# All eight score products of the first half summed on VectorE, with keys (1,3) ahead of the first spread and the high output products first

**Trace summary.** How to read it: one execution, slowest core, us unless ns; L and a number is a source line. 1 busy time by engine, 2 the same in 40 slices (tenths; PEclk the granted TensorE clock), 3 DMA queues, 4 the chain that set the end, 5 groups by cost and what they waited for, 6 DMA issues and landing times.

```text
span 82.9 us, 1525 instructions; the slowest of 8 cores (82.3 to 82.9 us)
## 1 busy us (share of the span) xinstructions
PE 77.6 (94%) x543; PEld 69.5 (84%) x543; DVE 64.6 (78%) x100; ACT 43.4 (52%) x107; POOL 57.0 (69%) x64
## 2 busy tenths in 40 slices
PE   4987999999999999999999999999999999999930
PEld 4755889999999996999999999996788888887820
DVE  2063507785586699998999999999898999999860
ACT  6244369756764766795435854663240084565200
POOL 0000089999999899969799999999670279983000
PEclk9999999999999999999999999999999999999999
DMA  1969999998589995679893200000004992003225
GB/s 37 228 176 275 291 322 308 228 184 250 127 263 270 394 336 188 206 181 236 266 293 118 106 0 0 0 0 0 4 0 79 186 207 43 0 0 121 99 111 176
DMA packets 7447, 13.07 MB, mean 158 GB/s; under 512 B 912, under 2 KB 1296, under 8 KB 7440
## 3 DMA queue, kind: packets, MB, share of 16 engines
q1 hardware_dynamic: 6912, 11.93, 49.1%
q0 software_dynamic: 528, 1.05, 7.2%
HBM read 11.93 MB, written 1.05 MB: 157 GB/s over the span
## 4 chain that ended last, share of the span: by engine, by line
PE 81%; DMA 8%; SPq 2%; POOL 2%; DVE 1%; ACT 1%; issue 1%; DVEq 0%
PE ps_q L356 26%; PE ps_k L356 25%; DMA raw<-in_wk 8%; PE ps_k L459 4%; PE ps_k L454 4%; PE ps_k L455 4%; PE ps_o L417 3%; PE ps_o L454 3%; PE ps_q L454 2%; PE ps_o L455 2%; PE ps_o L459 2%; PE ps_q L455 2%; PE ps_q L459 2%; POOL wk_lo L821 2%; SPq L317 1%; PE ps_s L428 1%
## 5 line engine op out<-in xcount | busy, mean ns | idle before, releaser
L821 POOL TENSOR_TENSOR wk_lo<-raw,wk_hi 128x512 fp32r<-128x512 f32 x7 | 9.1, 1305 | 9.8 <-ACT wk_hi L523 9.8
L661 DVE SCALAR_TENSOR_TENSOR score_terms_apart<-ps_q,biases,keys 128x768 f32<-128x768 f32 x10 | 10.1, 1014 | 3.1 <-PE ps_q L356 1.9
L681 DVE SCALAR_TENSOR_TENSOR value_terms_apart<-keys,key_to_value,ps_s 128x768 f32<-128x768 f32 x12 | 11.9, 1006 | 0.2 <-PE ps_s L428 0.2
L547 ACT ACTIVATE keys<-ps_k,neg_cond_key 128x257 f32<-128x257 f32 (+1 forms) x16 | 7.7, 479 | 7.9 <-PE ps_k L356 7.9
L356 PE MATMUL ps_q<-x_hi,wq_hi 128*128 128x256 f32 x64 | 10.5, 284 | 0.4 <-ACT wq_hi L523 0.4
L356 PE MATMUL ps_k<-x_hi,wk_lo 128*128 128x258 f32 (+1 forms) x64 | 10.6, 285 | 0.4 <-DVE wk_lo L631 0.2
L356 PE MATMUL ps_k<-x_lo,wk_hi 128*128 128x258 f32 (+1 forms) x64 | 10.7, 285 | 0.0
L356 PE MATMUL ps_k<-x_hi,wk_hi 128*128 128x258 f32 (+1 forms) x64 | 10.7, 286 | 0.0
L356 PE MATMUL ps_q<-x_hi,wq_lo 128*128 128x256 f32 x64 | 10.6, 285 | 0.0
L356 PE MATMUL ps_q<-x_lo,wq_hi 128*128 128x256 f32 x64 | 10.4, 281 | 0.0
L821 POOL TENSOR_TENSOR wo_lo<-raw,wo_hi 128x512 fp32r<-128x512 f32 x8 | 10.3, 1295 | 0.1
(11 more groups left out here) (100 smaller groups left out, 165.6 us busy)
## 6 DMA issues: line engine op xcount, KB each, us to landing
raw<-in_wk SPq DMA_DIRECT2D x8, 256.0 KB, 6.2
raw<-in_wq SPq DMA_DIRECT2D x8, 256.0 KB, 6.3
raw<-in_wv SPq DMA_DIRECT2D x8, 256.0 KB, 6.1
raw<-in_wo SPq DMA_DIRECT2D x8, 256.0 KB, 5.3
x_raw<-in_xT SPq DMA_DIRECT2D x4, 264.0 KB, 5.6
raw<-in_x SPq DMA_DIRECT2D x4, 256.0 KB, 4.5
raw<-in_bo POOLq DMA_DIRECT2D x1, 1024.0 KB, 10.6
out<-raw SPq DMA_DIRECT2D x3, 256.0 KB, 2.1
```

The costliest lines, as they stand in the source:

```text
L547: act.activation(dst, src, ACT.Identity, bias=neg_cond_key[:, c:c + 1]).then_inc(k_ready, 1)
L661: dve.scalar_tensor_tensor(dst, each_tap(ps_q[n % 2][:, 0:HALF]), bq[:, c:c + 1], window(c, h), ALU.add, ALU.mult).then_inc(score_term_rea ...
L681: dve.scalar_tensor_tensor(dst, window(c, h).rearrange("p j (b n) -> p b n j", b=2), key_to_value[:, c:c + 1], alpha, ALU.add, ALU.mult).t ...
L821: pool.tensor_tensor(w_lo[w][:, c, :], raw_slot(item), w_hi[w][:, c, :].bitcast(F32), ALU.subtract).then_inc(w_low_pool, 1)
```

**Old kernel.**

- time, median of 3 runs: 85.14 us (85.02 to 85.37)
- the profiled execution: 84.69 us, span 82.9 us (cores 82.3 to 82.9)
- granted TensorE clock: 0.997 to 1.0 on all cores
- busy share: TensorE, VectorE, ScalarE, GpSimd: 94%, 78%, 52%, 69%
- chain that ended last, share of TensorE, of VectorE: 81%, 1%
- twelve matmuls of one chunk of keys or queries, second half: 1.43 us
- one output product of 512 columns: 0.23 us

**Computes.**

```python
q = (x @ WQ_w + WQ_b).reshape(Bx, Lx, nh, d)            # 16 heads of 64
k = (x @ WK_w + WK_b).reshape(Bx, Lx, nh, d)
ak = (ax @ WK_w + WK_b).reshape(Bx, 1, nh, d)           # condition's key
av = (ax @ WV_w + WV_b).reshape(Bx, 1, nh, d)           # condition's value
pad_k = jnp.pad(k, ((0, 0), (1, 1), (0, 0), (0, 0)))
k_shift = jnp.stack([pad_k[:, t:Lx + t] for t in range(3)], axis=3)
K = jnp.concatenate([akb, k_shift], axis=3)             # akb, avb: broadcast over tokens
V = jnp.concatenate([avb, k_shift], axis=3)
scores = jnp.einsum('blhd,blhjd->blhj', q, K) / jnp.sqrt(jnp.float32(d))
alphas = jax.nn.softmax(scores, axis=-1)
att = jnp.einsum('blhj,blhjd->blhd', alphas, V).reshape(Bx, Lx, nh * d)
return x + (att @ WO_w + WO_b)                          # x: (4, 1024, 512) float32
```

**Change tried.**

`SUMMED` goes from 7 to 8, so VectorE adds the terms of all eight chunks of the first half and TensorE makes one collection for that half. That collection moves behind eight query matmuls of (1,0). Keys (1,3) move ahead of the first spread and queries (1,2) behind it; for that the second bank of `ps_k` is used by keys for two chunks longer, and the high copies that take that bank afterwards wait for it. VectorE makes the score terms (1,7) ahead of the low part of (0,4). In the outputs of the second half, the high products of both token tiles come ahead of the low products, of which tile 1 is first; only the low products wait for the low part.

```diff
@@ -86,7 +86,7 @@
 LAST_CS = (NC - 1,)
 
 
-SUMMED = 7
+SUMMED = 8
 FIRST_COLLECTS = 1 + NC - SUMMED
 
 SECOND_SUMMED = 6
@@ -271,7 +271,7 @@
 
         def key_bank(n):
 
-            return ps_k[n % 2 if n < NC + 2 else 0]
+            return ps_k[n % 2 if n < NC + 4 else 0]
 
         def score_slot(h, c):
 
@@ -381,7 +381,7 @@
                 if (h, c) == (1, 0):
                     before.append(((0, 1, 0), second_x_low_ready, 1))
                 if n >= 2:
-                    pe.wait_ge(k_ready, n - 1 if n < NC + 3 else n)
+                    pe.wait_ge(k_ready, n - 1 if n < NC + 5 else n)
                 cols = slice(0, XCOLS) if h == 0 else slice(1, HALF + 1)
                 dst = key_bank(n)[:, 0:XCOLS if h == 0 else HALF]
                 mm, ended = three_passes(dst, weights("k", c), tokens(h, cols), before, ks, **order)
@@ -442,7 +442,7 @@
                 if c == NC - 1:
                     mm.then_inc(o_done, 1)
 
-            def output_of(h, c, t):
+            def high_products(h, c, t):
                 pe.wait_ge(att_hi_ready, SEQ[h, c] + 1)
                 if h == 0 and t == 0:
                     pe.wait_ge(w_hi_ready, SPLIT.index(("o", c)) + 1)
@@ -450,15 +450,22 @@
                     if c == 0:
                         pe.wait_ge(score_sum_ready, SUMMED - 1 + SECOND_SUMMED - 1)
                 dst = ps_o[2 * h + t][:]
-                hi, lo = (part[h][:, c, t * P:(t + 1) * P] for part in (att_hi, att_lo))
+                hi = att_hi[h][:, c, t * P:(t + 1) * P]
                 pe.matmul(dst, hi, w_hi["o"][:, c, :], start=c == 0, stop=False)
                 pe.matmul(dst, hi, w_lo["o"][:, c, :], start=False, stop=False)
-                if t == 0:
+
+            def low_product(h, c, t):
+                if t == h:
                     pe.wait_ge(att_ready, SEQ[h, c] + 1)
                 ended = c == (LAST_CS[0] - 1 if (h, t) == (1, 1) else NC - 1)
-                mm = pe.matmul(dst, lo, w_hi["o"][:, c, :], start=False, stop=ended)
+                lo = att_lo[h][:, c, t * P:(t + 1) * P]
+                mm = pe.matmul(ps_o[2 * h + t][:], lo, w_hi["o"][:, c, :], start=False, stop=ended)
                 if ended:
                     mm.then_inc(o_done, 1)
+
+            def output_of(h, c, t):
+                high_products(h, c, t)
+                low_product(h, c, t)
 
             pe.wait_ge(warm_set, 1)
             warm_up(WARM)
@@ -478,15 +485,19 @@
                 queries_of(0, c)
             pe.wait_ge(x_hi_ready, ACT_X_PIECES)
             keys_of(1, 0, passes=PASSES[0::2], last=last)
-            for cc in range(SUMMED - 1, NC):
-                collect_scores(0, cc)
             queries_of(1, 0, passes=PASSES[0::2], last=last)
+            collect_scores(0, NC - 1)
             keys_of(1, 0, passes=PASSES[1:2], last=last)
             queries_of(1, 0, passes=PASSES[1:2], last=last)
-            for c in range(1, NC):
+            keys_of(1, 1)
+            queries_of(1, 1)
+            keys_of(1, 2)
+            keys_of(1, 3)
+            spread_weights(0)
+            queries_of(1, 2)
+            queries_of(1, 3)
+            for c in range(4, NC):
                 keys_of(1, c)
-                if c == 2:
-                    spread_weights(0)
                 queries_of(1, c)
 
             for c in range(NC - 3):
@@ -506,11 +517,15 @@
 
             pe.wait_ge(k_ready, 2 * NC)
             for c in range(NC - 1):
-                output_of(1, c, 0)
-                output_of(1, c, 1)
+                for t in range(2):
+                    high_products(1, c, t)
+                for t in (1, 0):
+                    low_product(1, c, t)
 
             for c in LAST_CS:
-                output_of(1, c, 0)
+                high_products(1, c, 0)
+                pe.wait_ge(att_ready, SEQ[1, c] + 1)
+                low_product(1, c, 0)
             for n in range(len(LAST_COLS)):
                 for c in LAST_CS:
                     last_rows_of(c, n)
@@ -564,7 +579,7 @@
                 if (h, c) in COPIES:
                     n = COPIES.index((h, c))
                     if n == 0:
-                        act.wait_ge(k_ready, NC + 2)
+                        act.wait_ge(k_ready, NC + 4)
                     else:
                         act.wait_ge(att_ready, SEQ[COPIES[n - 1]] + 1)
                     if (h, c) == LATER_COPIES[0]:
@@ -786,8 +801,8 @@
             value_low(0, 3)
             score_terms(1, 6)
             value_terms(0, 6)
+            score_terms(1, 7)
             value_low(0, 4)
-            score_terms(1, 7)
             value_terms(0, 7)
             logits_shifted(1)
             value_low(0, 5)
```

**Estimate beforehand.** The prediction took TensorE's row of matmuls to bound the kernel. It summed -0.1 us (collection), +0.3 us (second spread) and -0.1 us (last stage) to about +0.1 to +0.2 us, forecasting 85.3 us, range 84.7 to 85.9 us.

**Effect.** Run time went up by 0.61%.

The changed kernel takes 85.80 us (median of 6 runs, 85.44 to 85.91), the kernel before 85.09 us (6 runs, 85.00 to 85.37). The recorded ratio is 1.0061, 95% interval 1.0032 to 1.0090, so it is slower by 0.52 us (0.27 to 0.77 us); the two medians lie 0.71 us apart.

The account below looks back on a forecast made before the run.

Parts of the forecast that it names:

- the sum: Whole kernel: -0.1 us at the collection, +0.3 us at the second spread, -0.1 us in the last stage, about +0.1 to +0.2 us.
- the likeliest class: Whole kernel's time: within 0.5% of the kernel before, chance 0.48, against 0.22 for faster and 0.30 for slower.
- TensorE stands still at the one collection: First half's collection: one gone gives back 0.48 us, TensorE waits about 0.4 us for VectorE's sum, net about -0.1 us.
- VectorE's lateness: First spread to second softmax: VectorE starts the value terms about 1 us late, the second group_alpha about 0.7 us late.
- the wait at the second spread: TensorE's second spread, before at 63.21 us: waits some 0.3 us for group_alpha, which moves to 63.4 us.
- the gain of 0.1 us at the collection: First half's collection on TensorE: 0.48 us given back less a wait of about 0.4 us, net about -0.1 us.
- the last stage: Second half's outputs: the new order removes a wait of 0.1 us before a low product and absorbs about 0.5 us of lateness.

**Why the prediction held the time in its range, but with a wrong sum.**

**The outcome.** The forecast was 85.3 us with a range of 84.7 to 85.9 us and "within 0.5%" as the likeliest; measured were 85.80 us beside 85.09 us, slower by 0.61% (0.32 to 0.90%) by the recorded ratio. The time lies in the range, near its upper end; the likeliest class was missed by a little. The range held it by its width: the sum gave +0.1 to +0.2 us, and the trace shows +0.62 us.

**The main cause.** Keys (1,3) ahead of the first spread and the stop at the collection let that spread begin 1.5 us later on TensorE (9.77 us, not 8.25 us, after the second half's first key matmul), about 0.5 us later than VectorE can bear. VectorE, at work longer by the eighth sum, stands idle for it for 0.39 us on the slowest core, and its next softmax, and with it TensorE's second spread, comes that much later. With the spread put back behind keys (1,2), and all the rest of the change left in, the kernel took 84.88 us beside 84.85 us for the kernel before (ratio 1.0005, 0.9973 to 1.0037), and the last matmul came 48.59 us after the second half's first key matmul, not 49.10 us (48.48 us before). With the eighth sum taken back and the late spread left in, it came at 49.00 us: the loss stays, and VectorE only waits longer for the spread (1.09 us). So, each with the rest of the change around it, the eighth sum costs 0.1 us and the late spread 0.5 us. Taking away the stop does as much as putting back the spread: with the collection four key matmuls later, and keys (1,3) still ahead, the spread began at 9.30 us, VectorE no longer waited for it, and the last matmul came at 48.64 us.

**Right in kind, off in size: TensorE stands still at the one collection.** The prediction let the term and the sum of (0,7) end after TensorE had done its eight query matmuls, so that a wait of about 0.4 us eats most of the 0.48 us saved, with a net gain of 0.1 us. The trace shows a wait of 0.35 us ahead of the collection, and a stop that costs 0.43 us where it is counted from matmul start to matmul start. But the saving is 0.32 us, not 0.48 us: from the start of the first collection to the next key or query matmul it was 0.89 us with both collections on seven of the eight cores (0.95 us on the core that the forecast was read from), and it is 0.57 us with one, with the stop and without it. The one collection that is left is the longer one (256 columns against 192). So the net is a loss of 0.1 us; with the spread put back in its old place, it begins 0.09 us later than before.

**Right: VectorE's lateness.** The steps were: the spread ends 1.4 us later, the value terms start about 1 us late, there is no gap on VectorE up to the second softmax but the 0.34 us ahead of its peak, and the second group_alpha is late by about 0.7 us. Measured: value terms 1.29 us late (10.41 us, not 9.12 us, after the half's first key matmul), no gap, group_alpha 0.86 us late. It ends 22.11 us after the value terms start, before 22.54 us: closing the gap of 0.34 us took up 0.43 us. The sizes were a little low, mainly because the spread was taken to gain 0.1 us from the collection, where it lost 0.09 us.

**Wrong: the sum.** Two mistakes lie in it. First, the wait at the second spread was sized at some 0.3 us and measured +0.65 us. It was sized by setting the new end of group_alpha (63.4 us) against 63.21 us, where the chain of waits puts the spread before. But that is where the matmul ahead of it ended; the spread's own first matmul had started earlier:

```profile
62.82 0.39 PE L459 MATMUL ps_q<-wo_hi,att_lo 128*128 128x512 f32 x1
63.05 0.59 PE L428 MATMUL ps_s<-group_alpha,spread 128*128 128x192 f32 x4
63.48 0.42 PE L454 MATMUL ps_o<-wo_hi,att_hi 128*128 128x512 f32 x1
```

What counts is the slack: before, the spread's first matmul started 0.35 us after group_alpha's end; now it starts 0.14 us after it, the least that any trace here shows. So only 0.21 us of VectorE's lateness is absorbed, and 0.86 - 0.21 = 0.65 us reaches TensorE, as measured. Second, the gain of 0.1 us at the collection, which was none, was added to that. But a wait that ends when VectorE is done takes up whatever TensorE gained or lost ahead of it: what TensorE alone gains in front of the second spread can't be added to what comes out behind it. With the collection moved four key matmuls on, the outputs began 0.46 us earlier (24.07 us, not 24.52 us), and TensorE then still waited for group_alpha. That kernel's last matmul was earlier, by 0.46 us, only because its first spread, too, was earlier by 0.47 us and VectorE no longer waited for it.

**Right: the last stage.** High products of both tiles first should remove the wait of 0.1 us for a low part and bear VectorE's lateness. From the second half's first output product to the last matmul it is 11.09 us, not 11.20 us, and no low product waits. The balance is then +0.65 us at the second spread, +0.07 us behind it up to the first of these products, -0.11 us from there on. That makes +0.61 us; the last matmul is 0.62 us later.

**What to carry to other kernels.**

When a fixed list of work on the bounding engine feeds a second engine that feeds it back, follow the loop: a transfer of work away from the bounding engine pays only if its partner has room between the two points where they meet, and placing more work ahead of the hand-over spends that room as well. Behind a wait that another engine ends, gains from ahead of it are lost, unless they also let that other engine start earlier; so the terms on the two sides of such a wait aren't added. Take the lateness of the last to arrive, less the slack; the slack is the time from its end to the start of the work that waits, less the shortest such time that the traces show (here 0.35 - 0.14 us). A product that needs no late operand goes ahead of the one that does.

**What the runs showed of the hardware.**

A stop of TensorE costs more than the idle time that the profile shows. Ahead of the collection the changed kernel has these rows:

```profile
33.25 0.63 PE L356 MATMUL ps_q<-x_hi,wq_lo 128*128 128x256 f32 x4
34.24 0.64 PE L417 MATMUL ps_o<-first_score_term,tables 128*32 128x256 f32 x8 [0.35 <-DVE first_score_term L685]
34.81 0.73 PE L356 MATMUL ps_k<-x_lo,wk_hi 128*128 128x256 f32 x4
```

With the collection four key matmuls later there is no wait:

```profile
32.03 0.64 PE L356 MATMUL ps_q<-x_hi,wq_lo 128*128 128x256 f32 x4
32.51 0.64 PE L356 MATMUL ps_k<-x_lo,wk_hi 128*128 128x256 f32 x4
33.07 0.64 PE L417 MATMUL ps_o<-first_score_term,tables 128*32 128x256 f32 x8
33.64 0.74 PE L356 MATMUL ps_q<-x_lo,wq_hi 128*128 128x256 f32 x4
```

From the four matmuls' start to the collection's it is 0.99 us with the stop and 0.56 us without: 0.43 us is lost, where the idle time says 0.35 us. Behind the stop nothing more is lost: the collection's eight records take 0.57 us to the next start in both. At the second spread the rows of the changed kernel are:

```profile
63.89 0.40 PE L462 MATMUL ps_q<-wo_hi,att_lo 128*128 128x512 f32 x1
64.46 0.66 PE L428 MATMUL ps_s<-group_alpha,spread 128*128 128x192 f32 x4 [0.17 <-DVE group_alpha L741]
64.97 0.42 PE L454 MATMUL ps_o<-wo_hi,att_hi 128*128 128x512 f32 x1
```

Here 0.57 us stand ahead of the spread in place of 0.23 us before (62.82 to 63.05 us), and 0.51 us behind its start in place of 0.43 us (63.05 to 63.48 us): 0.42 us lost, with an idle time of 0.17 us. Idle time is counted from the end of the record ahead, and in a running row the next matmul starts well ahead of that end: four 256-column matmuls last 0.64 us and the next four start 0.48 us after their start (32.03 and 32.51 us), an overlap of 0.16 us at a granted clock of 1.0. The Trainium skill (TensorE: Matmul & The Clock Gate, Single matmul latency) states a constant of about 166 ns, at the higher clock, for a bf16 matmul on its own beside its columns. The overlap in this trace is of that size; as the profile's ends of matmuls are modelled, that is no measurement of its own.

VectorE's idle time hides a part in the same way. With the spread put back, the value terms start 0.10 us ahead of the end of the sum (40.50 + 0.97 us, and 41.37 us). The 0.39 us of idle time in the changed kernel thus stand for 0.49 us lost, which is the 0.5 us by which the late spread delays the end.

From the end of a VectorE instruction to the start of the matmul that waits for it is 0.14 us in the trace after, at the collection (33.14 + 0.96 to 34.24 us) and at the second spread (63.85 + 0.47 to 64.46 us) alike.
